# Adaptive layer norm block: the modulation columns of all four chunks are loaded in halves

### What does this kernel compute?

```python
mod = (_silu(L0_c) @ L0_wmod).reshape(L0_c.shape[0], 6, 1, -1)
sa, ca, ga, sb, cb, gb = (mod[:, 0], mod[:, 1], mod[:, 2], mod[:, 3], mod[:, 4], mod[:, 5])
ga = (2 * (ga >= 0) - 1) * jnp.maximum(jnp.abs(ga), 0.25)
gb = (2 * (gb >= 0) - 1) * jnp.maximum(jnp.abs(gb), 0.25)
h = _layernorm(x, axis=-1) * (1 + ca) + sa
x = x + ga * _L0_attn_ref(h, L0_attn_w_qkv, L0_attn_w_o)   # 16 heads of 128
h = _layernorm(x, axis=-1) * (1 + cb) + sb
x = x + gb * _L0_ffn_ref(h, ...)                           # 1408 hidden units, integer weights
```

### What was edited?

Every chunk of the columns is now loaded by two transfers of 256 KB, the blocks j = 0, 1 and then j = 2, 3, each with a semaphore of its own. VectorE and TensorE wait for the first half before block 0 and for the second before block 2. In chunk 0 TensorE now takes the shift and the scale of the first half, and then both of the second. Shift and scale of a chunk share a bank, and for chunk 0 only the first matmul of the shift starts the bank and only the last of the scale stops it. The loads keep their order, and 4 more are issued.

```diff
+IN_HALVES = (0, 1, 2, 3)
...
-        d_cols = [sem(f"d_cols{k}") for k in range(KT)]
+        d_cols = [[sem(f"d_cols{k}_{half}") for half in range(2)] for k in range(KT)]
...
+        def wait_cols(engine, k, j):
+
+            if j == 0 or (j == KT // 2 and k in IN_HALVES):
+                engine.wait_ge(d_cols[k][j // (KT // 2)], 16)
...
             for k in range(KT):
-                sp.dma_start(cols_in[:, k, :, :, :], wmod_cols[k, :, :, :, :]).then_inc(d_cols[k], 16)
+                if k in IN_HALVES:
+                    for half in range(2):
+                        js = slice(half * KT // 2, (half + 1) * KT // 2)
+                        sp.dma_start(cols_in[:, k, js, :, :], wmod_cols[k, :, js, :, :]).then_inc(d_cols[k][half], 16)
+                else:
+                    sp.dma_start(cols_in[:, k, :, :, :], wmod_cols[k, :, :, :, :]).then_inc(d_cols[k][0], 16)
                 if k == 2:
                     load_w0(0)
...
             def col_part(k, between=None):
...
-                dve.wait_ge(d_cols[k], 16)
+                wait_cols(dve, k, 0)
...
                 for j in range(1, KT):
+                    wait_cols(dve, k, j)
                     dve.wait_ge(s_colpart, KT * n + j)
...
-            def modulation_col(k, a):
+            def modulation_col(k, a, blocks=range(KT)):
...
-                    pe.wait_ge(d_cols[k], 16)
-                    for j in range(KT):
+                    for j in blocks:
+                        wait_cols(pe, k, j)
                         ins = pe.matmul(column, cols_in[:, k, j, a, :], cS[:, j:j + 1].broadcast_to([P, SPREAD]),
-                                        start=j == 0, stop=j == KT - 1)
-                if a == SCALE1:
+                                        start=j == 0 and (k, a) != (0, SCALE1), stop=j == KT - 1 and (k, a) != (0, SHIFT))
+                if a == SCALE1 and blocks[-1] == KT - 1:
                     ins.then_inc(s_cols, 1)
...
                 if t == 2:
-                    modulation_col(0, SHIFT)
-                    modulation_col(0, SCALE1)
+                    for blocks in (range(KT // 2), range(KT // 2, KT)):
+                        modulation_col(0, SHIFT, blocks)
+                        modulation_col(0, SCALE1, blocks)
```

### What did one profiled run look like?

How to read it: one execution, slowest core, us unless ns; L and a number is a source line. 1 busy time by engine, 2 the same in 40 slices (tenths; PEclk the granted TensorE clock), 3 DMA queues, 4 the chain that set the end, 5 groups by cost and what they waited for, 6 DMA issues and landing times.

```text
span 309.3 us, 4240 instructions; the slowest of 8 cores (307.7 to 309.3 us)
## 1 busy us (share of the span) xinstructions
PE 302.1 (98%) x1442; PEld 253.6 (82%) x1442; DVE 225.9 (73%) x406; ACT 186.8 (60%) x357; POOL 127.7 (41%) x112
## 2 busy tenths in 40 slices
PE   7899999999999999999999999999999999999994
PEld 7788888888888888888878888888887999888883
DVE  2888888878788877969888867759787958333335
ACT  5468468767768686765586695855782437353210
POOL 1153845889564555637275645553610210000000
PEclk9999999999999999999999999999999999999999
DMA  7992992266542961555243341300410009500003
GB/s 184 299 327 66 243 259 90 62 210 186 183 150 70 284 220 67 176 210 192 80 155 110 132 162 46 136 0 0 141 64 0 3 0 291 220 1 2 0 0 140
DMA packets 12727, 39.90 MB, mean 129 GB/s; under 512 B 1824, under 2 KB 2080, under 8 KB 12192
## 3 DMA queue, kind: packets, MB, share of 16 engines
q1 hardware_dynamic: 12272, 39.21, 40.9%
q10 hardware_dynamic: 432, 0.40, 0.4%
HBM read 38.55 MB, written 1.05 MB: 128 GB/s over the span
## 4 chain that ended last, share of the span: by engine, by line
PE 77%; issue 18%; DMA 2%; DVE 1%; ACT 1%; POOL 0%; POOLq 0%; SPq 0%
PE bank L1023 71%; DMA res<-x 2%; PE bank L1039 1%; PE bank L1154 1%; PE bank L1101 1%; PE bank L1250 1%; PE bank L1163 0%; ACT hF L549 0%; PE bank L1150 0%; PE bank L1104 0%; PE bank L1129 0%; POOL hT_hl L412 0%; ACT prob L586 0%; PE bank L1134 0%; POOLq L80 0%
## 5 line engine op out<-in xcount | busy, mean ns | idle before, releaser
L1023 PE MATMUL bank<-hT_hl,w_hl 128*128 128x512 f32 (+1 forms) x676 | 153.1, 382 | 0.0
L1023 PEld LDWEIGHTS bank<-hT_hl,w_hl 128*128 128x128 f32 x676 | 123.4, 188 | 24.8 <-issue 0.4
L380 POOL TENSOR_TENSOR w_hl<-wqkv_raw,w_hl 128x512 fp32r<-128x512 f32 x48 | 61.7, 1298 | 32.4 <-ACT w_hl L471 28.7
L1023 PE MATMUL bank<-wo_hl,v_hl 128*128 128x512 f32 x208 | 50.5, 390 | 0.0
L502 ACT ACTIVATE bank<-bank,neg_max 128x512 f32<-128x512 f32 x62 | 40.7, 657 | 11.4 <-DVE neg_max L716 11.4
L1023 PE MATMUL bank<-k_hl,q_hl 128*128 128x512 f32 x192 | 46.1, 389 | 0.0
L1023 PEld LDWEIGHTS bank<-wo_hl,v_hl 128*128 128x128 f32 x208 | 38.9, 188 | 8.0
L716 DVE TENSOR_REDUCE neg_max<-bank 128x1 f32<-128x512 f32 x64 | 42.0, 687 | 0.8 <-PE bank L1023 0.7
L1023 PEld LDWEIGHTS bank<-k_hl,q_hl 128*128 128x128 f32 x192 | 36.0, 188 | 7.5
L401 POOL TENSOR_TENSOR wo_hl<-wo_raw,wo_hl 128x512 fp32r<-128x512 f32 x16 | 20.6, 1296 | 30.2 <-ACT wo_hl L485 30.2
L406 POOL TENSOR_TENSOR v_hl<-v_sum,v_hl 128x512 fp32r<-128x512 f32 x15 | 19.4, 1296 | 25.1 <-ACT v_hl L532 24.9
(11 more groups left out here) (140 smaller groups left out, 388.3 us busy)
## 6 DMA issues: line engine op xcount, KB each, us to landing
w_int<-wffn SPq DMA_DIRECT2D x15, 768.0 KB, 5.8
wqkv_raw<-wqkv SPq DMA_DIRECT2D x15, 512.0 KB, 5.6
wqkv_raw<-wqkv SPq DMA_DIRECT2D x18, 256.0 KB, 3.5
wo_raw<-wo SPq DMA_DIRECT2D x16, 256.0 KB, 3.5
wqkv_raw<-wffn SPq DMA_DIRECT2D x3, 768.0 KB, 5.3
w_int<-wmod_cols SPq DMA_DIRECT2D x4, 512.0 KB, 9.7
hF<-wmod_rows SPq DMA_DIRECT2D x4, 512.0 KB, 9.2
res<-x SPq DMA_DIRECT2D x4, 256.0 KB, 5.4
```

The lines of the kernel that those rows point to most:

```text
L380: return pool.tensor_tensor(w_hl[:, h % 2, LO, cols], wqkv_raw[:, h % 2, a, :, :].rearrange("p k n -> p (k n)"), as_f32(w_hl[:, h % 2, HI, ...
L1023: ins = pe.matmul(out_, lhsT_hl(left), rhs_hl(right), start=start and n == 0, stop=stop and n == len(passes) - 1)
```

### How long did it take before?

| what | value |
|---|---|
| time, median of 3 runs | 311.04 us (310.86 to 311.09) |
| time of the profiled execution | 311.19 us |
| its span on the slowest core (core 1) | 309.3 us |
| spans of all cores | 307.7 to 309.3 us |
| TensorE matmul busy | 302.1 us (98%) |
| VectorE busy | 225.9 us (73%) |
| ScalarE busy | 186.8 us (60%) |
| GpSimd busy | 127.7 us (41%) |
| share of TensorE in the chain that ended last | 77%, with 18% issue, 2% DMA |
| granted TensorE clock, mean of each core | 0.998 to 1.000 |

### Faster or slower?

Change in run time: +0.23%.

With the change the kernel takes 311.62 us (median of 11 executions, 310.91 to 312.49) against 311.04 us before (11 executions). The ratio is 1.0023 with a 95% interval of 1.0012 to 1.0034: slower, by about 0.2%. Timed again in the third series of experiments the ratio was 1.0032 (1.0017 to 1.0046). Some executions run at a lower granted clock and take longer, whatever the kernel: one of the eleven before took 335.75 us, and the chips of the first two series of experiments held nearly every execution near 319 us at a mean clock of about 0.976, so the ratios leave such executions out, and of those two series only the first 24 us are read, in which the granted clock is 1.00 up to 22 us.

A forecast was written before the change was run, and what follows sets the result against it. The prediction took the chain from x's landing through norm, transposes and column modulation to q's first products as bounding 2.6 to 20 us. Gain 0 plus 0.1 us of waits, with run to run spread, gave 311.2 us, range 310.5 to 312.0 us.

The forecast's parts named there:

- The sum it made: Over the whole kernel: 0 us from earlier halves plus 0.1 us from extra waits, giving 311.2 us with run to run spread.
- The step that most of the delay vanishes in the backlog of loads: SyncE's four added issues delay q weights 1.3 us, what follows 1.8 us; the DMA engines are the limit and absorb most.
- strongest rival: Halves at 280 GB/s make columns 1.5 us longer, TensorE wait 0.3 us, VectorE as much: 311.8 us; slower over 0.2%: 0.24.
- The step that the q weights have a slack of 1.26 us: Head 0: GpSimd's cast of q weights ends at 15.08 us, the product needing it starts at 16.34 us.
- The step that no engine waits for the columns, so that the gain is 0: Column modulation: first chunk there by about 10.1 us, 1.4 us before use, so an earlier half releases nothing; gain 0.
- The step that the extra waits may put 0.1 us on the chain: Column modulation: the extra semaphore waits on TensorE and VectorE may add 0.1 us to the chain.

The follow-up runs named there:

- third series of experiments: Three runs on one chip: the change again, 312.39 us, 1.0032; VectorE waiting for both halves ahead of block 0, 312.37 us; chunks cut by partitions, 317.19 us.
- first two series of experiments: Two chips: second wait alone (319.28, 319.09 us), halved transfers alone (319.16, 319.12 us), the change (319.67 us), the kernel before (318.68 us); no verdict on whole times.

### Why was the prediction close and where it failed?

The forecast was 311.2 us, with a difference within 0.2% as the likeliest case; measured were 311.62 us and a ratio of 1.0023 (1.0012 to 1.0034). That is inside the range, and the interval does not say on which side of 0.2% the loss lies. The sum it made was 0 us gained and 0.1 us lost; about 0.7 us were lost by the ratio (0.58 us between the medians). The number held because the range was wide enough, not because the sum was right.

**The main cause: what lies behind the columns in the queue lands later.** The DMA engines were busy for 95 to 103% of the stretch from 6 to 14 us on every core, before and after, but moved fewer bytes: 2.39, 2.32 and 2.31 MB in three profiled executions of the change, against 2.47 and 2.46 MB in two of the kernel before, each the mean of eight cores. With whole transfers put back and the new waits kept it was 2.48 and 2.50 MB, so the transfers do it and not the waits, and with halved transfers, no second wait in the middle and the old order of chunk 0 it was 2.32 and 2.38 MB. At 2.31 MB in 8 us the missing 0.16 MB take 0.16 / 2.31 x 8 = 0.55 us, an estimate. The k weights of head 0 landed at 16.2 to 16.4 us in the four profiles with whole transfers and at 16.3, 17.0 and 17.5 us with the change, the first row load at 20.3 to 20.6 us and at 20.4, 21.0 and 21.5 us. The earliest of each three is from the one profiled execution, of 310.91 us, that shows no loss.

TensorE needs the products with these weights next, and waits. Followed back from 24 us, the chain ran over a load of q or k weights or the row load on 3 of 8 cores before and on none when the kernel before was run again; with the change it did on 3, 5 and 7 of 8 cores. On the slowest core of the last one the k weights landed at 18.24 us, and their low part held TensorE's weight load up by 0.83 us. On that chip the spans of all cores, over 19 executions before and 12 after at the same mean clock of 0.9986, rose from 308.72 to 309.43 us, by 0.71 us. No profile of the kernel before was kept from that chip.

**The step that most of the delay vanishes in the backlog of loads.** Most of it did, and what failed is that the sum put the rest at nothing. The four additional issues on SyncE were forecast to make the q weights 1.3 us later and what follows 1.8 us. They made the q weights 1.9 us and the k weights and the row load 2.3 us later at issue, since an issue took 0.55 to 0.8 us from the eighth or ninth on, not 0.44 us. Of this 0.4 us was left where the q weights landed, 0.7 us for the k weights and 0.5 us for the row load, in the mean of three profiles of the change against four with whole transfers. The engines never ran out of work; the backlog drained more slowly. That the forecast kept only as its strongest rival: halves at 280 GB/s rather than 380, the columns 1.5 us late, TensorE late by 0.3 us after 1.26 us of slack and the row load as much again, 311.8 us. The path is the one that the traces show, with 232 to 282 GB/s from 6 to 8 us against 301 to 320 GB/s with whole transfers. That its 311.8 us lies so near to 311.62 us is in part luck: the q weights came 0.4 us late and not 1.5 us, and the slack was not 1.26 us either, so that two errors cancelled.

**The step that the q weights have a slack of 1.26 us.** This was wrong for the other cores of that execution. The number came from core 1, whose x had landed 2 us late, so that every load had 2 us more time there. On core 0 of the same execution before, the timeline reads:

```profile
14.51 0.61 POOL L418 CAST w_hl<-wqkv_raw 128x512 fp32r<-128x512 f32 x1 [12.91 <-DMA wqkv_raw<-wqkv]
...
15.18 0.51 PE L1039 MATMUL bank<-hT_hl,w_hl 128*128 128x512 f32 x1 [0.70 <-POOL w_hl L418]
```

TensorE already waited 0.70 us for the cast there. Of the eight cores five had a slack below 0.1 us, two had 0.3 to 0.4 us, and only core 1 had more. In the second profile of the kernel before it lay between 0.1 and 1.1 us. So it differs by core and execution, and where it is nothing a later landing holds TensorE up at once.

**The step that no engine waits for the columns, so that the gain is 0.** This was true for the core that was read. On two other cores of that execution the chain did run over the load of the columns, one with an idle time of 0.45 us on TensorE. In four profiles with whole transfers it did so on 9 of 32 cores, in three of the change on none of 24, though on one core there VectorE still waited 0.31 us for columns. So the change took such waits away, as meant, and they were smaller than what it brought.

**The step that the extra waits may put 0.1 us on the chain.** The mechanism was right and the size half of what it is. VectorE's pair of accumulations with the wait between them takes 0.80 to 0.83 us instead of 0.74 to 0.75 us, for each of three chunks, and the stretch from its first to its last column sum 6.28 us instead of 6.07 us at best. With whole transfers and the second wait alone it was 6.28 us as well; with halved transfers and no second wait 6.12 us at best. How much of these 0.2 us reaches the end is not shown: where a load holds TensorE up, they can hide behind that wait. Taking VectorE's middle wait out of the change gave no clear gain: 1.0021 against 1.0032 with overlapping intervals, as VectorE then waited for the second half on seven of eight cores.

**What stays open.** Why the halved stream is slower is not shown. The part of a transfer that goes to one partition fell from 4 KB to 2 KB and the number of packets rose (823 to 1262 in the 8 us on one core each), while four more transfers were issued. The run meant to part the two, with transfers cut by partitions, brought a slowness of its own. The new order of the matmuls of chunk 0 was not tested by itself; its 16 matmuls take 1.92 us before and after. The Trainium skill, "DMA: Bandwidth & Descriptors", section "Measured (HBM→SBUF, 128 partitions, SWDGE, issued from GpSimd)", has it as a rule to batch transfers to 1 MiB or more, as smaller ones reach less of the peak; its figures are of single transfers. By that rule the halves lose rate, and the traces agree in sign: 2.47 MB in 8 us is 309 GB/s with columns of 512 KB each and 2.31 MB is 289 GB/s with 256 KB, many transfers being in flight in both.

### What carries over to other kernels?

Before a load is cut into pieces that can be used earlier, look at what stands behind it in the same queue: with the engines busy near 100%, fewer bytes in the same time make every later load late, and it costs at once where one of them is what an engine needs next. Read slack from several cores of the profile; the page shows the slowest core, and a core that was late for a reason of its own shows slack that the others don't have. A second wait inside a chain of small dependent instructions is not free even when it is long fulfilled: here it cost 0.06 to 0.08 us each time, 0.2 us in all.

### What did the runs show of the hardware?

Loads into 64 partitions at a time were slower than their bytes suggest. With each chunk in two transfers of 64 partitions, 1.92 MB moved in the 8 us in which 2.32 MB moved in halves over all 128 partitions, at a busy share of 98 to 104%, and the kernel took 317.19 us. The Trainium skill, "SBUF — State Buffer", sections "Door 1: The DMA port swizzle (why `[64,N]` ≈ `[32,N]`)" and "Can I just issue two DMAs to hit both halves?", has partitions 0 to 63 on half of the ports, and measured two transfers for the two halves at only 6% more than one of them. By that rule a cut by partitions loses rate, and the trace agrees in sign.

The warm-up, 44 equal transposes from 1.73 us on, ended anywhere between 8.03 and 9.68 us. Its rate steps up on the way. The windows of TensorE on core 3 of the kernel before, run again (window, us, PE busy with its count, granted clock, DMA share, GB/s):

```profile
4.00:5.00 1.00, 1.00 (x7) 1.00 1.51 275
5.00:6.00 1.00, 1.00 (x6) 1.00 0.48 164
...
7.00:8.00 1.00, 1.00 (x8) 1.00 0.89 277
8.00:9.00 1.00, 1.00 (x12) 1.00 1.09 320
```

and on core 3 with the second wait alone:

```profile
4.00:5.00 1.00, 1.00 (x7) 1.00 1.42 141
5.00:6.00 1.00, 1.00 (x11) 1.00 0.86 117
```

Six or seven transposes in a microsecond become 11 or 12, at 5 us in the second case and after 7 us in the first, with the same instructions ahead; the granted clock reads 1.00 throughout, so these rows don't say what steps. Where the step is late, the warm-up itself is what the transposes of x wait for: it leads the chain on 4 of 8 cores in the profiled execution after. What that does to a whole time was not measured.
